# One padded device-memory row per partition for all four images, in place of one per image

## The diff under test

The input and the output become tensors of [128 partitions, row]: one row per partition holds image 0's four tiles, then those of images 1, 2 and 3, 256 KB in all, and 2 KB of padding at its end. The step from one partition's data to the next's is so 258 KB in place of 66 KB, and the step from one image to the next 64 KB in place of 8448 KB (128 x 66 KB). The contiguous runs of each load and store (16, 8 or 4 KB per partition), their number, their order, their semaphores and the instructions of all engines are written as before. The host arranges the rows to match.

```diff
--- before.py
+++ after.py
@@ -17,17 +17,18 @@
 ROW_PAD = 512
 
 
-def gated_channel_kernel(nc: bass.Bass, x: bass.AP, conv: bass.AP, out: bass.AP, channels: int):
+def gated_channel_kernel(nc: bass.Bass, x: bass.AP, conv: bass.AP, out: bass.AP, images: int, channels: int):
 
     fp32 = mybir.dt.float32
     bf16 = mybir.dt.bfloat16
     ALU = mybir.AluOpType
     ACT = mybir.ActivationFunctionType
 
-    N, P, ROW = x.shape
+    P, ROW = x.shape
+    N = images
     TILES = channels // P
     C = channels
-    HW = (ROW - ROW_PAD) // TILES
+    HW = (ROW - ROW_PAD) // (N * TILES)
     CH = C // 2
     T = CH // P
     K = conv.shape[1] - 1
@@ -70,9 +71,10 @@
         return [(0, HW)]
 
 
-    x_t = x[:, :, 0:TILES * HW].rearrange("n p (t c) -> n t p c", t=TILES)
-    out_t = out[:, :, 0:TILES * HW].rearrange("n p (t c) -> n t p c", t=TILES)
-    out_p = out[:, :, 0:TILES * HW].rearrange("n p (t c) -> n p t c", t=TILES)
+
+    x_t = x[:, 0:N * TILES * HW].rearrange("p (n t c) -> n t p c", n=N, t=TILES)
+    out_t = out[:, 0:N * TILES * HW].rearrange("p (n t c) -> n t p c", n=N, t=TILES)
+    out_p = out[:, 0:N * TILES * HW].rearrange("p (n t c) -> n p t c", n=N, t=TILES)
     FIRST_TILE = {"left": 0, "right": T}
 
     ctx = ExitStack()
@@ -416,11 +418,11 @@
     def dram(name, shape, kind):
         return nc.dram_tensor(name, shape, fp32, kind=kind).ap()
 
-    row = channels // PARTITIONS * height * width + ROW_PAD
-    x = dram("x", [images, PARTITIONS, row], "ExternalInput")
+    row = images * channels // PARTITIONS * height * width + ROW_PAD
+    x = dram("x", [PARTITIONS, row], "ExternalInput")
     conv = dram("conv", [2, taps + 1], "ExternalInput")
-    out = dram("out", [images, PARTITIONS, row], "ExternalOutput")
-    gated_channel_kernel(nc, x, conv, out, channels)
+    out = dram("out", [PARTITIONS, row], "ExternalOutput")
+    gated_channel_kernel(nc, x, conv, out, images, channels)
     return nc
 
 
@@ -431,11 +433,12 @@
     images = x.shape[0] // NCORES
     nc = build_program(images, x.shape[1], x.shape[2], x.shape[3], conv.shape[1] - 1)
     tiles = x.shape[1] // PARTITIONS
-    row = tiles * x.shape[2] * x.shape[3]
-    rows = np.zeros((x.shape[0], PARTITIONS, row + ROW_PAD), x.dtype)
-    rows[:, :, :row] = x.reshape(x.shape[0], tiles, PARTITIONS, -1).swapaxes(1, 2).reshape(-1, PARTITIONS, row)
-    in_maps = [{"x": rows[core * images:(core + 1) * images], "conv": conv} for core in range(NCORES)]
+    row = images * tiles * x.shape[2] * x.shape[3]
+    rows = np.zeros((NCORES, PARTITIONS, row + ROW_PAD), x.dtype)
+    rows[:, :, :row] = x.reshape(NCORES, images, tiles, PARTITIONS, -1).transpose(0, 3, 1, 2, 4)\
+        .reshape(NCORES, PARTITIONS, row)
+    in_maps = [{"x": rows[core], "conv": conv} for core in range(NCORES)]
     result = run_bass_kernel_spmd(nc, in_maps, core_ids=list(range(NCORES)))
-    out = np.concatenate([result.results[core]["out"] for core in range(NCORES)], axis=0)
-    out = out[:, :, :row].reshape(x.shape[0], PARTITIONS, tiles, -1).swapaxes(1, 2)
+    out = np.stack([result.results[core]["out"] for core in range(NCORES)])[:, :, :row]
+    out = out.reshape(NCORES, PARTITIONS, images, tiles, -1).transpose(0, 2, 3, 1, 4)
     return np.ascontiguousarray(out).reshape(x.shape)
```

## The program it belongs to

```python
xl, xr = jnp.split(x, 2, axis=1)
Ch = C // 2
g = jnp.mean(xl, axis=(2, 3)).reshape(N, 1, Ch)
q = jax.nn.sigmoid(_conv1d(g, w_q, b_q))[:, 0, :]      # 5 taps along the channels
qk = q[:, :, None] * q[:, None, :]
qk = jax.nn.softmax(qk.reshape(N, Ch * Ch), axis=-1).reshape(N, Ch, Ch)
value = xl.transpose(0, 2, 3, 1).reshape(N, H * W, Ch)
att = jnp.einsum('npc,ncd->ndp', value, qk).reshape(N, Ch, H, W)
x1 = xl * att
gl = jnp.mean(xr, axis=(2, 3)).reshape(N, 1, Ch)
al = jax.nn.sigmoid(_conv1d(gl, w_loc, b_loc)).reshape(N, Ch, 1, 1)
x2 = xr * al + xr
return jnp.concatenate([x1, x2], axis=1) + x
```

## The kernel as it stood

| what | before |
|---|---|
| time, median of 3 runs | 207.03 us (206.38 to 207.65) |
| the profiled execution's own time | 206.66 us |
| its span on the slowest core, core 4 | 205.0 us (the cores: 201.3 to 205.0) |
| PE busy | 153.0 us, 75% |
| DVE busy / ACT busy | 72.4 us / 73.1 us |
| data moved by a core | 67.18 MB at a mean of 328 GB/s |
| packets of the queue for loads and stores | 6464 |

### Its profile

How to read it: one execution, slowest core, us unless ns; L and a number is a source line. 1 busy time by engine, 2 the same in 40 slices (tenths; PEclk the granted TensorE clock), 3 DMA queues, 4 the chain that set the end, 5 groups by cost and what they waited for, 6 DMA issues and landing times.

```text
span 205.0 us, 1224 instructions; the slowest of 8 cores (201.3 to 205.0 us)
## 1 busy us (share of the span) xinstructions
PE 153.0 (75%) x354; PEld 73.0 (36%) x354; DVE 72.4 (35%) x82; ACT 73.1 (36%) x89; POOL 4.9 (2%) x11
## 2 busy tenths in 40 slices
PE   1002439999999999999999999999999999700000
PEld 0000433444644454464445444544544454200000
DVE  5920010433223229722322674034239285400000
ACT  0076489762200089952005997300294000000000
POOL 8100000000000000000000000000000000000000
PEclk9999999988888888888888888888888888865555
DMA  5999999999999999999989999999999999999995
GB/s 163 275 297 313 323 329 345 339 339 352 321 344 336 339 326 369 371 353 360 329 213 275 285 329 323 376 387 364 353 352 329 342 355 358 352 358 348 324 360 203
DMA packets 6472, 67.18 MB, mean 328 GB/s; under 512 B 578, under 2 KB 578, under 8 KB 1602
## 3 DMA queue, kind: packets, MB, share of 16 engines
q1 hardware_dynamic: 6464, 67.11, 97.2%
q10 hardware_dynamic: 2, 0.00, 0.0%
HBM read 33.55 MB, written 33.55 MB: 327 GB/s over the span
## 4 chain that ended last, share of the span: by engine, by line
PE 74%; DMA 8%; ACT 2%; issue 2%; DVE 1%; SPq 0%; DVEq 0%; ACTq 0%
PE att L384 67%; DMA img<-x 8%; PE z_left L353 2%; PE z_left L358 2%; PE z_right L374 2%; ACT sum_junk L232 1%; PE z_left L366 1%; DVE img L306 1%; ACT prob L244 0%; DVE prob L299 0%; ACT tanh_q L239 0%; SPq L155 0%; DVE left_rep L287 0%; DVE half_q L292 0%; DVE inv_total L297 0%
## 5 line engine op out<-in xcount | busy, mean ns | idle before, releaser
L384 PE MATMUL att<-img,prob 128*128 128x512 f32 x256 | 137.7, 704 | 1.0 <-DVE prob L299 1.0
L384 PEld LDWEIGHTS att<-img,prob 128*128 128x128 f32 x256 | 56.2, 223 | 72.1 <-issue 72.1
L306 DVE SCALAR_TENSOR_TENSOR img<-att,img 128x1024 f32<-128x1024 f32 x32 | 39.2, 1224 | 79.4 <-PE att L384 79.4
L232 ACT ACTIVATE sum_junk<-img 128x2048 bf16<-128x2048 f32 x32 | 61.1, 1911 | 6.5 <-DMA img<-x 4.3
L250 ACT ACTIVATE gain<-z_right,half_bias 128x2 f32<-128x2 f32 x4 | 1.1, 262 | 57.9 <-PE z_right L374 57.9
L353 PE MATMUL z_left<-band_q,left_rep 128*128 128x256 f32 x16 | 6.3, 507 | 19.1 <-DVE left_rep L287 19.0
L321 DVE TENSOR_SCALAR img<-img,gain 128x4096 f32<-128x4096 f32 x8 | 18.5, 2350 | 0.4
L353 PEld LDWEIGHTS z_left<-band_q,left_rep 128*128 128x128 f32 x16 | 3.6, 244 | 22.2 <-issue 22.1
L287 DVE TENSOR_SCALAR left_rep<-ones,left_sum 128x128 f32<-128x128 f32 x8 | 2.6, 342 | 13.6 <-ACT sum_junk L232 13.6
L239 ACT ACTIVATE tanh_q<-z_left,half_bias 128x258 f32<-128x258 f32 x4 | 1.9, 477 | 15.0 <-PE z_left L358 15.0
L232 ACT ACTIVATION_READ_ACCUMULATOR sum_junk<-img 128x1 f32 x32 | 6.0, 188 | 0.0
(11 more groups left out here) (18 smaller groups left out, 13.3 us busy)
## 6 DMA issues: line engine op xcount, KB each, us to landing
img<-x SPq DMA_DIRECT2D x16, 2048.0 KB, 31.1
out<-img SPq DMA_DIRECT2D x12, 2048.0 KB, 29.2
out<-img SPq DMA_DIRECT2D x8, 1024.0 KB, 10.8
taps_row<-conv ACTq DMA_DIRECT2D x1, 0.0 KB
```

The costliest lines, as they stand in the source:

```text
L232: nc.scalar.activation(sum_junk[:, :], img[:, n % SLOTS, FIRST_TILE[side] + t, s * SUM:(s + 1) * SUM], ACT.Copy, accum_out=into[:, t, s:s ...
L306: nc.vector.scalar_tensor_tensor(xl, att[:, (n * G + g) % GBUF], 1.0, xl, ALU.add, ALU.mult)\
L384: att_mm = nc.tensor.matmul(att[:, group % GBUF, d, :], prob[:, n % 2, c, d * P:(d + 1) * P], img[:, n % SLOTS, c, g * GC:(g + 1) * GC], s ...
```

## On the chip

The kernel needs nearly the same time, 0.31% more.

| | before | after |
|---|---|---|
| time, median of 19 runs each | 207.04 us (206.38 to 207.96) | 207.68 us (206.95 to 208.81) |
| ratio | | 1.0031, 95% interval 1.0019 to 1.0043 |
| span of the profiled execution, slowest core | 205.0 us (core 4) | 205.8 us (core 3) |

The change costs 0.64 us. Single executions of the two kernels overlap, but the interval of the ratio lies clear of 1.

A forecast was written before the change was run, and what follows sets the result against it. The prediction took device memory moving 67.18 MB as the bound: 204.8 us at 328 GB/s, plus 1.7 us between span and time, and a little for the spread of the runs, gave 206.8 us, range 203 to 212.

The forecast's parts named there:

- What sets the end: Whole kernel: device memory moving 67.18 MB sets the end, 204.8 us at 328 GB/s; stores go on 22 us after computing.
- I take the rate as unchanged: Loads and stores of the whole kernel: new addresses leave the mean rate of 328 GB/s as it was, so 204.8 us.
- little for the spread of the runs: Last addition to the sum, after 204.8 us and 1.7 us, giving 206.8 us; no size of its own stated.
- The rival that had the sign: Rows in flight fall on fewer independent memory parts: 5% less rate, 312 GB/s, 217 us; slower by over 1% had 0.30.
- The outcome within 1%: Time of the whole kernel stays within 1% of before; chance 0.42.
- The argument for "unchanged": Loads and stores: steps of 33 and 129 times 2 KB both give 128 partitions different offsets in every 256 KB.
- Room upwards: Stretches reach 342 and 349 GB/s; a mean 1.5% higher would give 204 us; faster by over 1% had chance 0.28.

## Afterwards

### Why the time stayed where it was but for 0.3%, and why the prediction missed that

**What sets the end: right.** The prediction held that the transfers of 67 MB per core set the end and not the computing engines. The profiles confirm it in a way that hadn't been foreseen. In the profile after the change TensorE was busy for 131.7 us instead of 153.0, since its granted clock stayed at 1.00 to 110 us where it had been 0.81 from about 43 us on in the profile before (slowest core). VectorE's last product ended at 172.7 us instead of 179.4. The faster clock isn't the change's doing: 55 of 57 further executions of the kernel before had it too (0.87 to 0.89 over the span on all cores), and their median was 207.0 us, no earlier than the 206.66 us of the profiled execution with the slow clock. What TensorE gains turns into waiting, first for the loads of the fourth image (2.08 us of work from 110 to 125 us), then into a longer drain of stores.

**How much the layout moves: nearly right in size, wrong in sign.** The step that failed was "I take the rate as unchanged": it put what the new addresses cost at nothing, and the sum came to 206.8 us, a trifle under the kernel before. The term is not zero: the change measured +0.64 us (207.68 us against 207.04, ratio 1.0031, interval 1.0019 to 1.0043). That the forecast lay under the kernel before had no mechanism behind it: the sum started from one execution of 206.66 us, 0.4 us under the median, and the "little for the spread of the runs" that it added isn't worked out from any row. The rival that had the sign, 5% less rate and 217 us, was some 16 times too large. The outcome within 1% had been given the largest chance, 0.42.

**The main cause is the input's wide step from one partition to the next, 258 KB in place of 66 KB.** With that step in the input alone the kernel took 207.81 us (1.0037 of before); with it in the output alone 206.88 us (1.0002); with it in the input while the images stayed 33 MB apart 208.08 us (1.0047). In the profile it shows as a wider spread among the 16 DMA engines in the early loads: from the first to the last engine of the fifth load it was 2.2 to 2.9 us in the four profiles with the 258 KB step in the input, and 1.4 to 1.7 us in the four with 66, 256 or 322 KB (256 and 322 KB on another chip than three of the former four; no 258 KB step was traced there). The same split holds for each of the first eleven loads. The first engine of that load was done at 35.4 to 35.8 us in the former four and at 35.3 to 35.8 in the latter; the last landed at 37.9 to 38.3 us in place of 36.8 to 37.4. The mean of the 16 engines hardly differs (36.5 to 36.7 us against 36.1 to 36.5), so it is some engines that come late and not the whole load. A load counts as landed only with its last engine, and later stages wait for landings, so a late engine can delay the rest; that this is how the early spread becomes the 0.6 to 1.0 us at the end is argued and not shown. Already the twelfth load no longer tells the two groups apart: it landed at 81.3 to 82.2 us with the 258 KB step and at 80.7 to 81.5 us without. The last store landed at 203.9 to 204.6 us in the one and at 203.4 to 204.0 in the other.

**The argument for "unchanged" was unsound.** It said that both steps are odd numbers of 2 KB and so spread the partitions over 128 different offsets in every 256 KB. A kernel with input rows of exactly 256 KB, all at one offset, took 207.42 us (1.0022, interval 1.0005 to 1.0039), no worse than the padded 258 KB (1.0037). So the offsets inside 256 KB don't decide. The way in which the rival was put, few positions in terms of 64 KB blocks, fails by the same run. A plain "wider is worse" doesn't fit the 322 KB step, whose spread was 1.4 us and whose time was 207.31 us (1.0014, interval 0.9997 to 1.0031); that time alone doesn't rule it out, and no 258 KB step was measured on the same chip. All 24 runs with 322 or 256 KB together lie 0.18% above the kernel before, so a small cost of any wide step isn't excluded. The section "Latency and other measured facts" of the Trainium skill's page "DMA: Bandwidth & Descriptors" names large powers of two as bad steps, with 164 GB/s at 2 MiB but still 207 GB/s at 512 KiB, against 214 at 4 MiB padded by 4 KiB. The small cost of 256 KB here (0.22% of the time) agrees with how weak the effect is at the small end, and no run here has a step of 512 KB or more. Why 258 KB, of the four steps, makes some DMA engines late stays open.

**Room upwards: overrated.** The prediction saw 342 and 349 GB/s in single stretches as room for a gain over the mean of 328. After the change the same stretches, 110 to 150 and 150 to 183 us, had 337 and 352 GB/s, so they are as fast in either layout. The mean is lower because of the start (163 GB/s in the first 5 us before, 140 after), the dip near 105 us (213 before, 172 after), where the fourth image's loads wait until the first image's stores have landed, and the end. All three stand in the profiles of both layouts, and a change of addresses alone doesn't remove them. The Trainium skill's "HBM Reference" (section "Specifications (TRN2)") gives about 358 GB/s per core when both cores of a pair stream; the two late stretches lie just under it, but two slices of 5 us near 85 and 136 us show 395 and 400 GB/s, and from 80 to 90 us of their spans all eight cores of the kernel after moved 375 to 392 GB/s, so in short stretches the measurement goes above it, with both cores of a pair at work.

### What to carry to other kernels

When the DMA share is 1.0 and stores still drain after the last computation, read the end from the bytes and the rate, and count a faster engine as nothing: here one profiled execution had 133.0 us of TensorE work and took 207.00 us (only the output changed), another 153.0 us and took 206.66 us (the kernel before). Look at the clock rows of two profiles, and at other executions of the same kernel, before a difference in TensorE's busy time is put down to a change. For a change of layout, don't argue the rate from the residues of one step; here the steps of 256, 258 and 322 KB in the input cost 0.1% to 0.5%, without a visible rule. Change input and output one at a time, and look at the time between the first and the last DMA engine of a load: it set the 258 KB step apart in single profiles, though not the small cost of 256 KB.

### What the hardware showed beyond that

- The granted clock of TensorE differed between profiles with the same instructions. In the profile of the kernel before it fell to 0.81 between 39 and 43 us on six of the cores and at 78 us on the other two. In the kernel with only the output changed, which takes the same time, it was 1.00 on all cores until the wait after 110 us. In both TensorE of the slowest core had been busy without a gap since 31 us. Over whole spans it was 0.81 to 0.84 in the profile of the kernel before and 0.87 to 0.89 in the seven other profiles. In 55 of 57 more executions of the kernel before it was 0.87 to 0.89 on all cores as well, so neither the kernel nor its layout decides it. What does wasn't found; it had no price here.
- In the gap in which TensorE of the kernel after waited for the fourth image (2.08 us of work from 110 to 125 us), its granted clock fell to 0.50 (1.2 GHz). It was 1.00 again from 133 to 174 us.
- Two kilobytes of padding on rows of 256 KB bought nothing for the loads: 207.42 us without (1.0022 of the kernel before), 207.81 us with it (1.0037).
